# The last eight weight pieces of a down projection taken one token group at a time, on eight cores

## What was changed

In the second block the ordinary down pass ends after piece 55. Pieces 56 to 63 are then taken group by group: for each of the eight token groups 32 matmuls run into the group's one bank, and the group is copied, normed, scaled and stored by itself. Pieces 56 to 58 stay in the ring. Pieces 59 to 63 have buffers of their own, over the scratch of the earlier selection step, and are loaded just ahead of piece 40.

```diff
+    last_w = {59 + i: A(94464 + 2048 * i, 2048) for i in range(5)}
+    LAST_PIECES = (59, 60, 61, 62, 63, 56, 57, 58)
...
-    def down_units():
+    def down_units(n):
         yield 0, 0
-        for k in range(1, 64):
+        for k in range(1, n):
             yield 0, k
             yield 1, k - 1
-        yield 1, 63
+        yield 1, n - 1
...
-            for half, k in down_units():
+            for half, k in down_units(56 if blk else 64):
...
+        for tt in range(8):
+            for k in LAST_PIECES:
+                if k >= 59:
+                    w = last_w[k]
+                    t.wait_ge(wt_in[k - 59], 16)
+                else:
+                    i = piece(1, 128 + k)
+                    w = ring[i % 4]
+                    t.wait_ge(w_land[i % 4], 16 * (i // 4 + 1))
+                for r in range(4):
+                    mm = t.matmul(bank(tt), A(hoff(1, 4 * (k - 48) + r) + tt * 128, 128),
+                                  w[:, r * 512:(r + 1) * 512], start=False,
+                                  stop=(k == LAST_PIECES[-1] and r == 3))
+            mm.then_inc(dn_done, 1)
...
-                    if fq == 3 and tt % 4 == 3:
-                        row_scales(v, blk, tt // 4)
-            if blk:
-                v.wait_ge(dn_done, 64)
-                for tt in range(8):
-                    for fq in range(2, 4):
-                        v.tensor_scalar(ostl[tt][:, 512 * fq:512 * fq + 512], A(r2off(1, tt, fq), 512),
-                                        mv[:, 2 * tt:2 * tt + 1], rs[:, tt:tt + 1],
-                                        ALU.subtract, ALU.mult).then_inc(f_dve, 1)
+                    if blk == 0 and fq == 3 and tt % 4 == 3:
+                        row_scales(v, tt // 4)
+                    if blk and fq == 3:
+                        last_rows(v, tt)
+
+    def last_rows(v, tt):
+        v.wait_ge(bn_done, 56 + tt + 1)
+        if tt == 0:
+            v.wait_ge(f_act, 8)
+            wait_used(v, piece(1, 128 + 55))
+        one = lambda a: a[:, tt:tt + 1]
+        v.bn_aggr(mv[:, 2 * tt:2 * tt + 2], stats[:, 24 * tt:24 * tt + 24]).then_inc(ag_done, 1)
+        v.wait_ge(ag_done, 8 + tt + 1)
+        v.tensor_scalar(one(ve), mv[:, 2 * tt + 1:2 * tt + 2], EPS, None, ALU.add).then_inc(ve_done, 1)
+        v.wait_ge(rs_done, 2 + tt + 1)
+        v.scalar_tensor_tensor(one(nb), mv[:, 2 * tt:2 * tt + 1], -1.0, one(rs),
+                               ALU.mult, ALU.mult).then_inc(nb_done, 1)
+        for fq in range(2, 4):
+            v.tensor_scalar(ostl[tt][:, 512 * fq:512 * fq + 512], A(r2off(1, tt, fq), 512),
+                            mv[:, 2 * tt:2 * tt + 1], one(rs), ALU.subtract, ALU.mult).then_inc(f_dve, 1)
...
-                    if fq == 3 and tt % 4 == 3:
-                        scales_act(a, blk, tt // 4)
-            if blk:
-                for tt in range(8):
-                    a.wait_ge(nb_done, 3 + tt // 4)
-                    for fq in range(2):
-                        a.activation(ostl[tt][:, 512 * fq:512 * fq + 512], A(r2off(1, tt, fq), 512),
-                                     AF.Identity, bias=nb[:, tt:tt + 1], scale=rs[:, tt:tt + 1]).then_inc(f_act, 1)
-
-    def scales_act(a, blk, half):
-        b = 2 * blk + half
-        four = lambda x: x[:, 4 * half:4 * half + 4]
+                    if blk == 0 and fq == 3 and tt % 4 == 3:
+                        scales_act(a, tt // 4, 4 * (tt // 4), 4)
+                    if blk and fq == 3:
+                        scales_act(a, 2 + tt, tt, 1)
+                        if tt == 0:
+                            wait_used(a, piece(1, 128 + 55))
+                        a.wait_ge(nb_done, 2 + tt + 1)
+                        for f in range(2):
+                            a.activation(ostl[tt][:, 512 * f:512 * f + 512], A(r2off(1, tt, f), 512),
+                                         AF.Identity, bias=nb[:, tt:tt + 1],
+                                         scale=rs[:, tt:tt + 1]).then_inc(f_act, 1)
+
+    def scales_act(a, b, t0, n):
         a.wait_ge(ve_done, b + 1)
-        a.activation(four(lv), four(ve), AF.Ln).then_inc(lv_done, 1)
+        a.activation(lv[:, t0:t0 + n], ve[:, t0:t0 + n], AF.Ln).then_inc(lv_done, 1)
         a.wait_ge(lv_done, b + 1)
-        if blk:
+        if b >= 2:
             a.wait_ge(nb_done, 2)
-        a.activation(four(rs), four(lv), AF.Exp, scale=-0.5).then_inc(rs_done, 1)
+        a.activation(rs[:, t0:t0 + n], lv[:, t0:t0 + n], AF.Exp, scale=-0.5).then_inc(rs_done, 1)
...
-        for g in range(4, 384):
+        for g in range(4, piece(1, 128 + 59)):
+            if g == piece(1, 128 + 40):
+                p.wait_ge(h_done, 128)
+                p.wait_ge(sel_done, 128)
+                for k in range(59, 64):
+                    p.dma_start(out=last_w[k], in_=wd[k]).then_inc(wt_in[k - 59], 16)
             wait_used(p, g - 4)
             load_piece(p, g)
```

More of the change, by code:

```diff
@@ L495, in build_program @@
     w_land = [S("w_land%d" % i) for i in range(4)]
+    wt_in = [S("wt_in%d" % i) for i in range(5)]
     w_used = S("w_used")
@@ L892, in threshold, with row_scales @@
         v.tensor_tensor(m1, m2, n1, ALU.max).then_inc(thr, 1)
-    def row_scales(v, blk, half):
-        b = 2 * blk + half
-        v.wait_ge(bn_done, 32 * blk + 28 + 4 * half)
-        if blk:
-            v.wait_ge(f_act, 8)
+    def row_scales(v, half):
+        v.wait_ge(bn_done, 28 + 4 * half)
         for tt in range(4 * half, 4 * half + 4):
             v.bn_aggr(mv[:, 2 * tt:2 * tt + 2], stats[:, 24 * tt:24 * tt + 24]).then_inc(ag_done, 1)
-        v.wait_ge(ag_done, 4 * b + 4)
+        v.wait_ge(ag_done, 4 * half + 4)
         pair = mv[:, 8 * half:8 * half + 8].rearrange("p (t x) -> p t x", x=2)
@@ L905, in row_scales @@
         v.tensor_scalar(four(ve), pair[:, :, 1], EPS, None, ALU.add).then_inc(ve_done, 1)
-        v.wait_ge(rs_done, b + 1)
+        v.wait_ge(rs_done, half + 1)
         v.scalar_tensor_tensor(four(nb), pair[:, :, 0], -1.0, four(rs), ALU.mult, ALU.mult).then_inc(nb_done, 1)
```

## What the kernel has to compute

```python
# x: (4, 4096, 2048)
x = _layernorm(x + attention(x, W_Q, W_K, W_V, W_O, ...))   # three tiers of heads, causal
h = silu(x @ w_gate) * (x @ w_up)                           # (2048 -> 8192)
h_sparse = keep the 2 largest |h| of every 4
x = _layernorm(x + h_sparse @ w_down)                       # (8192 -> 2048), then norm over 2048
```

## The kernel as it stood

| | |
|---|---|
| median of 3 runs (lowest, highest) | 4749.89 us (4612.95, 5260.22) |
| the profiled execution | 4636.7 us, span 4635.2 us |
| spans of the eight cores | 4589.2 to 4635.2 us |
| mean granted TensorE clock, by core | 0.967 to 0.973 |
| PE, ACT, DVE, POOL busy | 90%, 27%, 21%, 6% |
| chain that ended last: PE, DMA, issue, ACT, DVE | 81%, 9%, 4%, 3%, 2% |
| weight pieces of the down pass (`ar<-wd`) | x128, 512.0 KB, 5.0 us from issue to landing |

### One profiled run, no edit

How to read it: one execution, slowest core, us unless ns; L and a number is a source line. 1 busy time by engine, 2 the same in 40 slices (tenths; PEclk the granted TensorE clock), 3 DMA queues, 4 the chain that set the end, 5 groups by cost and what they waited for, 6 DMA issues and landing times.

```text
span 4635.2 us, 52570 instructions; the slowest of 8 cores (4589.2 to 4635.2 us)
## 1 busy us (share of the span) xinstructions
PE 4168.0 (90%) x19877; PEld 1820.7 (39%) x20272; DVE 974.9 (21%) x1622; ACT 1233.5 (27%) x1399; POOL 294.7 (6%) x560
## 2 busy tenths in 40 slices
PE   4587877897789887799999999999999999999996
PEld 1243332342233322344444444444444444444443
DVE  1123214211311112232222221000122222220001
ACT  0123425553667677111111110000321111110001
POOL 1000000000000000000000000000000000000000
PEclk9799989998999999999999999999999999999998
DMA  7645454455462344444444444445554444444444
GB/s 122 115 103 125 103 97 112 104 118 99 113 132 83 110 108 106 65 91 78 77 75 77 78 78 70 76 75 112 131 96 76 75 77 78 78 70 76 75 76 114
DMA packets 203126, 431.25 MB, mean 93 GB/s; under 512 B 67072, under 2 KB 111232, under 8 KB 201344
## 3 DMA queue, kind: packets, MB, share of 16 engines
q0 software_dynamic: 80064, 271.42, 35.2%
q1 hardware_dynamic: 122816, 156.44, 11.8%
HBM read 636.26 MB, written 62.91 MB: 151 GB/s over the span
## 4 chain that ended last, share of the span: by engine, by line
PE 81%; DMA 9%; issue 4%; ACT 3%; DVE 2%; POOL 0%; DVEq 0%; ACTq 0%; another core or an unknown queue 0%; SPq 0%; POOLq 0%
PE ps L687 38%; PE ps L703 19%; PE ps L656 7%; PE ps L635 4%; PE ps L570 4%; PE ps L595 3%; DMA ar<-wo 3%; DMA ar<-wq 3%; PE ps L603 2%; PE ps L608 2%; ACT ar L922 2%; DMA kspill<-ar 2%; DMA ar<-fw 1%; PE ps L584 1%; DVE ar L757 1%
## 5 line engine op out<-in xcount | busy, mean ns | idle before, releaser
L687 PE MATMUL ps<-ar 128*128 128x512 bf16 x8029 | 1761.7, 379 | 12.5 <-DVE ar L789 2.1
L687 PEld LDWEIGHTS ps<-ar 128*128 128x128 bf16 x8192 | 801.8, 98 | 972.0 <-issue 6.9
L922 ACT ACTIVATE ar<-ps 128x1024 bf16<-128x1024 f32 (+1 forms) x864 | 798.4, 974 | 786.1 <-PE ps L635 784.7
L703 PE MATMUL ps<-ar 128*128 128x512 bf16 x4010 | 881.6, 379 | 7.9 <-DVE ar L827 3.4
L703 PEld LDWEIGHTS ps<-ar 128*128 128x128 bf16 x4096 | 400.0, 98 | 483.3 <-issue 4.3
L656 PE MATMUL ps<-ar 128*128 128x512 bf16 (+3 forms) x1853 | 443.6, 361 | 110.4 <-DVE ar L757 99.2
L827 DVE TENSOR_TENSOR ar<-ar,ps 128x1024 bf16<-128x1024 bf16 x128 | 156.3, 1221 | 1260.2 <-PE ps L687 1260.2
L964 ACT ACTIVATE ar<-ar 128x1024 bf16<-128x1024 bf16 x128 | 135.2, 1057 | 1062.1 <-DVE ar L877 1019.3
L635 PE MATMUL ps<-ar 64*128 64x512 bf16 (+3 forms) x1920 | 284.1, 362 | 58.4 <-ACT ar L922 28.2
L656 PEld LDWEIGHTS ps<-ar 128*128 128x128 bf16 x1920 | 149.5, 99 | 356.9 <-issue 273.5
L968 ACT ACTIVATE ar<-ps 128x512 bf16<-128x512 f32 x64 | 33.1, 602 | 856.1 <-PE ps L703 856.1
(11 more groups left out here) (79 smaller groups left out, 1498.7 us busy)
## 6 DMA issues: line engine op xcount, KB each, us to landing
ar<-wg POOLq DMA_DIRECT2D x128, 512.0 KB, 5.1
ar<-wu POOLq DMA_DIRECT2D x128, 512.0 KB, 5.0
ar<-wd POOLq DMA_DIRECT2D x128, 512.0 KB, 5.0
ar<-vspill SPq DMA_DIRECT2D x24, 768.0 KB, 6.8
ar<-xs POOLq DMA_DIRECT2D x32, 512.0 KB, 12.8
ar<-vspill SPq DMA_DIRECT2D x24, 576.0 KB, 5.9
kspill<-ar SPq DMA_DIRECT2D x96, 128.0 KB, 2.3
vspill<-ar SPq DMA_DIRECT2D x64, 192.0 KB, 2.3
```

Source lines behind the costliest of these rows:

```text
L687: mm = t.matmul(bank(bb + 2 * gu + th), ring[i % 4][:, kc * 128:(kc + 1) * 128], A(x1off(blk) + kc * 1024 + th * 512, 512), start=(kc == 0 ...
L703: mm = t.matmul(bank(tt), A(hoff(blk, 4 * q16 + r) + tt * 128, 128), ring[i % 4][:, r * 512:(r + 1) * 512], start=(q16 == 0 and r == 0), s ...
L922: a.activation(es[x % 2][:, c0:c0 + w * n].rearrange("p (b n) -> p b n", b=w), ps[:, 512 * b0:512 * (b0 + w)].rearrange("p (b n) -> p b n" ...
```

## Timing with the edit

Run time stayed within half a per cent, down by 0.36%.

The kernel became a little faster: the ratio of its time to that of the kernel before is 0.9964, 95% interval 0.9948 to 0.9980, so 0.36% or about 17 us of 4609, within the 2% for which the forecast gave a chance of 0.92. Over all executions its median is 4998.33 us (4583.18 to 5320.19, 11 runs), beside 4763.12 us for the kernel before. The other five took 4583.18 to 4598.22 us (median 4592.58); the four such runs of before took 4604.69 to 4612.95 us (median of 4607.21 and 4609.4: 4608.3).

What follows compares the result with a forecast made beforehand. TensorE was taken to bound the kernel until its last matmul, the output store after it; 37.2 us of tail less 11 gave 26 us gained, leading from 4636.7 and 4613 to 4611 and 4587; forecast 4600 us, range 4575 to 4730.

Steps and rivals of the forecast that it cites:

- main mechanism: Kernel's end: seven of eight token groups are stored beneath matmuls, only the last group's work stays behind; gain 26 us.
- tail before: From the last matmul at about 4598.0 us to the end at 4635.2, before the change: 37.2 us.
- tail after: Behind the last matmul, one group's chain 3.0, scaling 1.6, store issue 0.7, transfer 3.7, latency about 2: 11 us.
- late weight load: Five early loads ahead of piece 40 in the down pass: its load has some 20 us to land, no wait expected.
- The way to the other side: Last 256 matmuls: stores beside them or one bank halve their rate, 56 us more against 26 gained, 4667 us.

## Looking back

### Why the prediction was right in its main mechanism and wrong in its numbers

**Main cause of the outcome.** The gain is the overlap of the output's stores with matmuls, and no other part of the change showed a gain. Before, the tail from the last matmul to the end was 30.3 to 36.6 us over the cores, most of it the store of 8.4 MB; after, 8.9 to 9.6 us. With the new order and the per-group norms kept, but all stores held until the last group was scaled, the tail was 27.2 to 31.4 us again and the ratio to the kernel before 1.0011 (0.9997 to 1.0025) instead of 0.9964.

**What was right.** That 256 matmuls would take the same time in the new order: 55.42 us for the 256, 0.2165 us each, against 102.90 / 476 = 0.2162 in the order of before. Adding 32 times in a row into one PSUM bank cost nothing, nor did the stores beside them, at a granted clock of 1.00, the 2.4 GHz level. From one group's eviction to the next it is 6.91 us, 215.9 ns for each of 32 matmuls. The Trainium skill, "TensorE: Matmul & The Clock Gate", section "Wait — 56ns, not 53.3ns?", gives 215.7 ns from start to start for 512 columns once warm; the trace agrees with 215.9. It was also right, but for the last 0.5 MB of the seventh, that seven of eight groups are stored beneath matmuls: copy, statistics, scales and scaling of a group take 4.5 us from eviction to the end of the scaling (4582.17 to 4586.71) in a period of 6.91.

**What failed: the size, forecast at 26 us, measured at about 17** (0.36%; the interval allows 9 to 24). The three terms:

| term | forecast | measured |
|---|---|---|
| tail before | 37.2 us | 32.5 us, mean of eight cores |
| tail after | 11 us | 9.1 us |
| late weight load | 0 | 5.1 us, mean of eight cores: 3.2 of waiting, 1.9 of slower matmuls behind it |
| net | 26 us | 32.5 - 9.1 - 5.1 = 18.3 us |

The 1 us between 18.3 and 17 is inside the interval.

1. *The tail before was read from one core.* The forecast put the last matmul of the profiled core 0 at 4598.0 us; its row gives 4529.81 + 68.80 = 4598.6, so the tail is 36.6 us and not 37.2. More matters that this execution took 4636.7 us, 28 us above the median of the runs that the ratio rests on, and that core 0 had the longest tail of its eight cores. Its store ran beside that of core 1: cores 0 and 1 finished their matmuls 2.9 us apart and wrote at 255 to 316 GB/s, with tails of 36.6 and 36.0 us. The other six cores had 30.3 to 32.5 us. The forecast took 283 GB/s as the price of a store, where it was the price beside a neighbour; that the neighbour is the reason rests on how such pairs read in the traces (last section), not on a run made for it.

2. *No wait was expected for the five early loads.* This step gave the load of piece 40 three pieces of matmuls, 20 us, to land. On core 5 the load is issued at 4390.72 and needed at 4403.99: 13.3 us. Only the second half of a piece's matmuls frees its buffer, and it runs a step after the first half of the next piece; from there four half pieces of 3.45 us remain, less 0.5 for the issue. The piece ahead and the five early ones were queued before it, at 3.07 us each at the measured 171 GB/s, and it landed 4.1 us late. On the eight cores PE waited 1.6 to 4.6 us. On six of them the granted clock then fell to its 1.2 GHz level for some microseconds (0.51 on core 5 from 4408 to 4414), so that the cost was 1.8 to 7.6 us. The wait vanished from all cores when the same loads were issued two pieces apart (longest landing on core 3 7.2 instead of 19.0 us), and appeared (1.2 to 6.6 us) when the burst was added to the kernel before. So the step that failed is this term, put at nothing; the runs put it at 5.1 us.

3. *The tail after, 11 us, was 9.* The chain from the eviction to the first scaled tile was estimated at 3.0 us and took 3.0 (4582.17 to 4585.19), the scaling 1.6 and took 1.5. The store was put at 0.7 of issue, 3.7 of transfer and 2 of latency, the last of which no run shows by itself. From the end of the last scaling, 4586.71, to the end of the span at 4591.0 the three took 4.3: at the 405 GB/s that core 4 reached before the change while its neighbour did not store, 1.05 MB take 2.6 us instead of 3.7, an estimate that leaves 1.7 for the other two.

**The time and its range.** 4600 us was forecast, with 4575 to 4730. The runs that the ratio rests on, 4583 to 4598, lie in it, close to the point. That is in part luck: the profiled time of before that the sum started from was 28 us above those runs, and the point was drawn between it and the lowest time. The median of all executions, 4998.33 us, lies far above 4730, so the range failed at its upper bound. Two of the three times of before on which that bound was set, 4749.89 and 5260.22 us, lay above it already, and the sum has no term for a lower granted clock (0.81 to 0.92 in the executions of 4998 to 5320 us, against 0.97), which cost 400 to 730 us; why it falls is open. The change did not bring it: the kernel before has a median of 4763.12 us and reaches 5312.08.

**The way to the other side did not come about.** It supposed that stores or the one bank halve the rate of matmuls; PE had no gap in those 56 us.

### What to carry to other kernels

Where the store at the end of a kernel can be spread beneath its last matmuls, finish one output group at a time and store it while the next is computed. Here the tail shrank to one group's, as a group's matmuls (6.91 us) take longer than both its store (2.6 to 3.7 us) and its norm (4.5 us). Read the tail from every core and not only from the slowest. Loads added to a stream with a shallow ring should be spread (two pieces apart left no wait here), and their room counted from the issue that the ring's semaphore really allows, here 13.3 us and not three whole pieces. Count a wait of PE with the slower matmuls behind it: 3.2 us of waiting cost 5.1.

### What the runs showed of the hardware

A short wait of PE can cost nearly twice its length. On core 5, 4.11 us without matmuls were followed by 6 us at a granted clock of 0.51, and the ring fell back 7.1 us; on cores 2 and 4 a wait of 1.6 us cost only 1.8.

Neighbouring cores slow each other's stores, as far as the traces tell. Before the change, core 4 began to store when its neighbour, core 5, was still computing. DMA of core 4 in 5 us windows (window, its length, busy us of PE, PEld, DVE, ACT and POOL, granted clock, DMA share, GB/s):

```profile
4570.00:4575.00 5.00, 0.00 (x0) 0.00 (x0) 0.00 (x0) 3.34 (x5) 0.00 (x0) 0.50 1.03 406
4575.00:4580.00 5.00, 0.00 (x0) 0.00 (x0) 0.00 (x0) 0.00 (x0) 0.00 (x0) 0.50 1.02 405
4580.00:4585.00 5.00, 0.00 (x0) 0.00 (x0) 0.00 (x0) 0.00 (x0) 0.00 (x0) 0.50 1.09 262
```

and of core 5, which issued its first store at 4577.41:

```profile
4580.00:4585.00 5.00, 0.00 (x0) 0.00 (x0) 3.53 (x8) 5.00 (x8) 0.00 (x0) 0.50 1.09 290
4585.00:4590.00 5.00, 0.00 (x0) 0.00 (x0) 0.00 (x0) 2.24 (x4) 0.00 (x0) 0.50 1.04 327
4590.00:4595.00 5.00, 0.00 (x0) 0.00 (x0) 0.00 (x0) 0.00 (x0) 0.00 (x0) 0.50 1.03 420
4595.00:4600.00 5.00, 0.00 (x0) 0.00 (x0) 0.00 (x0) 0.00 (x0) 0.00 (x0) 0.50 1.02 419
```

For the first 2 us both still moved about 400 GB/s (core 5: 406 from 4579 to 4580). Then core 4 falls from 405 to 262 GB/s, and core 5 rises from 290 to 420 once core 4 has ended (span 4589.2 us). The Trainium skill, "HBM Reference", section "Specifications (TRN2)", says that two cores of a domain share its bandwidth, about 425 GB/s for one alone and about 358 each together. Alone, the trace comes near it (405 to 420). Together, cores 2 and 3 agree with 351 to 365 GB/s between 4590 and 4600, while cores 0 and 1, at 255 to 316 between 4605 and 4630, and 4 and 5, at 262 and 290, are lower; the measurement decides. The tails follow: in the three profiles that store at the end, the pairs whose last matmuls were 2.9 to 3.1 us apart had 35.5 to 36.6 us, all others 27.2 to 32.5 us. No run set that distance on purpose, so the link is seen and not tested, and why some pairs sink further is open.
